# Embedding lookup in the front stage: one-hot products replaced by indirect DMAs from GpSimd

**Profiler page.** The page is one execution under the profiler, slowest core; times in us unless marked ns, Lnnn a source line. Parts: engine busy times, 40 slices in busy tenths (PEclk is TensorE's granted clock), DMA queues, the critical chain, the costliest instruction groups (busy, mean ns, idle before and its releaser), DMA issues. The chain is left out here.

```text
span 847.9 us, 14486 instructions; the slowest of 8 cores (836.5 to 847.9 us)
## 1 busy us (share of the span) xinstructions
PE 796.3 (94%) x4220; PEld 559.0 (66%) x4220; DVE 704.6 (83%) x2020; ACT 658.5 (78%) x1333; POOL 604.5 (71%) x698
## 2 busy tenths in 40 slices
PE   4998778999999999999999999999999999998897
PEld 3983745675767666676767676767576766766565
DVE  3549668999999999999999999999999997756525
ACT  3423278999999999999889999989999999866430
POOL 0425359988888989898879888888888898845210
PEclk9998869999999999999999999999999999999866
DMA  7300000002000200020020002000200000000000
GB/s 184 118 1 1 2 0 1 2 1 100 1 2 1 100 1 1 16 86 0 2 99 2 2 1 100 1 1 2 100 2 1 0 2 2 1 1 1 1 1 13
DMA packets 4474, 20.16 MB, mean 24 GB/s; under 512 B 2192, under 2 KB 2775, under 8 KB 3340
## 3 DMA queue, kind: packets, MB, share of 16 engines
q1 hardware_dynamic: 4396, 19.23, 6.7%
HBM read 18.97 MB, written 0.26 MB: 23 GB/s over the span
## 5 line engine op out<-in xcount | busy, mean ns | idle before, releaser
L954 POOL TENSOR_TENSOR k_wlow<-k_w,k_whigh 128x512 fp32r<-128x512 f32 x384 | 494.1, 1310 | 86.5 <-ACT k_whigh L1227 86.5
L1416 DVE SCALAR_TENSOR_TENSOR k_w<-bank,k_ew 128x512 f32<-128x512 f32 x512 | 344.9, 678 | 22.9 <-PE bank L1036 14.1
L1223 ACT ACTIVATE k_ew<-bank 128x512 f32<-128x512 f32 x512 | 298.7, 597 | 10.0 <-PE bank L1007 7.6
L1227 ACT ACTIVATE k_whigh<-k_w 128x512 fp32r<-128x512 f32 x384 | 242.5, 632 | 41.5 <-DVE k_w L1416 39.1
L1028 PE MATMUL bank<-k_whigh,k_thigh 128*128 128x512 f32 x384 | 215.8, 562 | 4.0 <-ACT k_kvs L1239 3.6
L1007 PE MATMUL bank<-k_pieces,k_sel 128*128 128x512 f16 x512 | 198.2, 388 | 8.5 <-DVE k_w L1416 7.4
L1036 PE MATMUL bank<-k_wlow,k_thigh 128*128 128x512 f32 x384 | 154.8, 403 | 0.2 <-POOL k_wlow L954 0.2
L1033 PE MATMUL bank<-k_whigh,k_tlow 128*128 128x512 f32 x384 | 154.2, 402 | 0.0
L1031 PE MATMUL bank<-k_w,k_table 128*128 128x512 f32 x256 | 133.3, 602 | 0.0
L1007 PEld LDWEIGHTS bank<-k_pieces,k_sel 128*128 128x128 f16 x512 | 53.9, 106 | 92.5 <-issue 46.3
L1028 PEld LDWEIGHTS bank<-k_whigh,k_thigh 128*128 128x128 f32 x384 | 74.7, 195 | 26.6 <-issue 16.6
(11 more groups left out here) (295 smaller groups left out, 1178.7 us busy)
## 6 DMA issues: line engine op xcount, KB each, us to landing
k_table<-in_table SPq DMA_DIRECT2D x8, 2048.0 KB, 7.3
k_sel<-in_pair_sel SPq DMA_DIRECT2D x1, 512.0 KB
bxcx<-in_ssm_bc SPq DMA_DIRECT2D x1, 256.0 KB, 2.7
wk<-in_wq_pk_keys SPq DMA_DIRECT2D x1, 256.0 KB, 10.0
out<-h SPq DMA_DIRECT2D x2, 128.0 KB, 2.0
wtab<-in_w_tables SPq DMA_DIRECT2D x1, 218.2 KB
e_w<-in_w SPq DMA_DIRECT2D x1, 130.0 KB
wq<-in_wq SPq DMA_DIRECT2D x1, 128.0 KB
```

Of the source, the lines that this page charges most:

```text
L954: G.tensor_tensor(wlow[:, r, :], wt[:, r, :], whigh[:, r, :].bitcast(F32), ALU.subtract).then_inc(s["wlow"], 1)
L1223: A.activation(ew[:, g % 4, :], Z[g % 4][:], ACT.Exp).then_inc(s["exp"], 1)
L1227: A.activation(whigh[:, g % RING, :], wt[:, g % RING, :], ACT.Copy).then_inc(s["whigh"], 1)
L1416: V.scalar_tensor_tensor(wt[:, g % RING, :], Z[g % 4][:], -SHIFT, ew[:, g % 4, :], ALU.is_ge, ALU.mult).then_inc(s["weight"], 1)
```

**Starting point.**

| | us |
|---|---|
| median of 3 runs | 841.54 |
| the three runs | 841.24, 841.54, 850.25 |
| the profiled execution's own time | 849.73 |
| its span (slowest core; the others 836.5 to 838.4) | 847.9 |
| PE busy | 796.3 |
| DVE busy | 704.6 |
| ACT busy | 658.5 |
| POOL busy | 604.5 |

**Task.**

```python
combined = jnp.concatenate([E_et[event_type], E_fc[fault_class], E_sc[syscall_class],
                            E_of[opcode_family], E_tt[transition_type], E_rc[result_class]], axis=-1)
z = ternary_linear(combined, W, b)       # scale = mean|W|; W -> clip(round(W/scale), -1, 1) * scale
h = layer_norm(z, gamma, beta)           # (B, 512, 64)
h = h + ssm(layernorm(h))                # two scans, forward and backward
h = h + product_key_memory(layernorm(h)) # 8 heads, top 16 of 4096 keys, causal attention
h = h + window_attention(layernorm(h))
h = h + mixture_of_experts(layernorm(h))
```

**Change tried.** The ids arrive as 128 partitions by 48 (8 tiles of tokens by 6 tables). GpSimd issues 48 indirect DMAs, each of which fetches 128 rows of 16 floats (64 bytes) from one table in HBM into `rows`; a column of ones and zeros pad them to 128. For each batch TensorE transposes four tiles of `rows`, ScalarE copies them out of PSUM, and TensorE multiplies by the weights `wt` (bias included, zero-padded). The one-hots, the spreading of ids, `pick` and `rowtab` go. GpSimd's other work in the stage stands behind the 48 issues in its program. The first table of the memory layer is sent ahead of the constants, and ScalarE's conversion of it moves ahead of the second round of `deviate`. The fills after the key products go from 40 to 12 and those at the end from 36 to 6; the four before the tables go.

```diff
-        wtab = sb("wtab", [EMB + 1, D + 4 * P])
-        wt, tab = wtab[:, 0:D], wtab[:, D:]
+        wt = sb("wt", [P, D])
         tern = sb("tern", [EMB, D])
         ones = sb("ones", [P, P])
         colsum = sb("colsum", [EMB, 4])
-        rowtab = sb("rowtab", [P, 4, D])
         small = sb("small", [P, SMALL])
         prm = small[:, 0:6].rearrange("p (d c) -> p d c", d=2)
-        rowid, sgn, dx = small[:, 6:10], small[:, 10:11], small[0:D, 11:13]
-        multiple = small[:, 13:13 + ANGLES]
-        ids = sb("ids", [6, B, S], I32)
-        ids16 = sb("ids16", [6, B, S], F16)
-        pick = sb("pick", [6, 4, P], F16)
-        off = sb("off", [P, 2, S], F16)
-        hot = sb("hot", [P, 4, B, S])
+        sgn, dx = small[:, 6:7], small[0:D, 7:9]
+        multiple = small[:, 9:9 + ANGLES]
+        ids = sb("ids", [P, NT * TABLES], U32)
+        rows = sb("rows", [P, NT, P])
+        rows_t = sb("rows_t", [P, B, S])
...
-            for dst, src, landed in ((ids[:], "id0", ids_in), (wtab[:], "w_tables", weights_in), (small[:], "small", small_in),
-                                     (pick[:], "pick", pick_in), (bxcx[:], "ssm_bc", ssm_in), (ident[:], "ident", ssm_in),
+            for dst, src, landed in ((ids[:], "id0", ids_in), (wt[:], "w_t", weights_in), (small[:], "small", small_in),
+                                     (bxcx[:], "ssm_bc", ssm_in), (ident[:], "ident", ssm_in),
                                      (ssm["gamma_beta"][:], "gamma_beta", ssm_in), (wk[:], "wq_pk_keys", keys_in)):
                 sp.dma_start(dst, io[src]).then_inc(landed, 16)
+            first = mem["table"][:, 0].rearrange("p t d -> p (t d)")
+            sp.dma_start(first, io["table"][:, 0:JT * P]).then_inc(mem["loaded"][0], 16)
             for dst, src in ((selz32[:], io["tile_sel"]), (causal[:], io["causal"]), (ssm["wq"][:], io["wq"]), (mem["wo"][0:D], io["wo"]),
...
-            for i in range(2):
-                sp.dma_start(mem["table"][:, i].rearrange("p t d -> p (t d)"),
-                             io["table"][:, i * JT * P:(i + 1) * JT * P]).then_inc(mem["loaded"][i], 16)
+            sp.dma_start(mem["table"][:, 1].rearrange("p t d -> p (t d)"), io["table"][:, JT * P:2 * JT * P]).then_inc(mem["loaded"][1], 16)
...
-            def one_hot(i):
-
-                b, chn = i // len(ACT_HOT), ACT_HOT[i % len(ACT_HOT)]
-                act.wait_ge(ids_spread, 4 * b + chn + 1)
-                A.activation(off[:, i % 2], IDS[chn][:], ACT.Abs, bias=rowid[:, chn:chn + 1], scale=-1.0).then_inc(off_ready, 1)
-                act.wait_ge(off_ready, i + 1)
-                A.activation(hot[:, chn, b, :], off[:, i % 2], ACT.Relu, bias=1.0, scale=-1.0).then_inc(hot_act, 1)
-
...
-            act.wait_ge(ids_in, 16)
-            for b in range(B):
-                A.activation(ids16[:, b], ids[:, b], ACT.Copy).then_inc(ids_ready, 1)
             act.wait_ge(decays, 2)
             A.activation(v(R), v(AD), ACT.Exp).then_inc(radius, 1)
             A.activation(ssm["decay"][:], v(AD), ACT.Exp).then_inc(radius, 1)
-            for i in range(len(ACT_HOT)):
-                one_hot(i)
-            act.wait_ge(rowtab_ready, 1)
-            A.activation(rowtab[:], ROWTAB[:, 0:4 * D].rearrange("p (c d) -> p c d", c=4), ACT.Copy).then_inc(rowtab_copied, 1)
-            for i in range(len(ACT_HOT), B * len(ACT_HOT)):
-                one_hot(i)
...
                 A.activation(ssm["skip"][:, d, :], ident[0:D, 0:D], ACT.Copy, scale=dx[:, d:d + 1]).then_inc(parts, 1)
             for b in range(B):
+                act.wait_ge(rows_turned, b + 1)
+                A.activation(rows_t[:, b, :], GATHERED[b][:], ACT.Copy).then_inc(rows_copied, 1)
+            for b in range(B):
                 deviate(nc, k, act, EMBEDDING, b)
             act.wait_ge(coeff, 2)
             for d in range(2):
                 A.activation(g[:, d, 0, :], bx[:, d, 1, :], ACT.Copy, scale=q[:, SCI, d:d + 1]).then_inc(scaled, 1)
                 A.activation(g[:, d, 1, :], bx[:, d, 1, :], ACT.Copy, scale=q[:, SCR, d:d + 1]).then_inc(scaled, 1)
+            act.wait_ge(mem["loaded"][0], 16)
+            raw, high, _ = first_table(0)
+            A.activation(high, raw, ACT.Copy).then_inc(thigh, 1)
...
-            def spread(b):
-
-                if b == 0:
-                    pe.wait_ge(pick_in, 16)
-                pe.wait_ge(ids_ready, b + 1)
-                for chn in range(4):
-                    if b:
-                        if chn in ACT_HOT:
-                            pe.wait_ge(off_ready, ACT_HOT.index(chn) + 1)
-                        else:
-                            pe.wait_ge(hot_dve, 1)
-                    T_.matmul(IDS[chn][:], pick[:, chn, :], ids16[:, b, :], start=True, stop=True).then_inc(ids_spread, 1)
+            def turn_rows(b):
+
+                pe.wait_ge(rows_in[b], TABLES * TT * 16)
+                for t in range(TT):
+                    last = T_.transpose(GATHERED[b][:, t * P:(t + 1) * P], rows[:, b * TT + t, :], ident[:])
+                last.then_inc(rows_turned, 1)
 
             def embed(b):
 
-                pe.wait_ge(hot_dve, b + 1)
-                pe.wait_ge(hot_act, len(ACT_HOT) * (b + 1))
+                pe.wait_ge(rows_copied, b + 1)
                 for t in range(TT):
-                    for chn in range(4):
-                        last = T_.matmul(EMBED[b][:, t * D:(t + 1) * D], hot[:, chn, b, t * P:(t + 1) * P], rowtab[:, chn, :],
-                                         start=(chn == 0), stop=(chn == 3))
+                    last = T_.matmul(EMBED[b][:, t * D:(t + 1) * D], rows_t[:, b, t * P:(t + 1) * P], wt[:], start=True, stop=True)
                 last.then_inc(z_ready, 1)
 
             def fill(n, out):
@@ -386,28 +359,24 @@
             fill(8, 1)
             pe.wait_ge(sums_ready, 1)
             T_.matmul(COL[0:EMB, 0:1], ones[0:EMB, 0:EMB], colsum[:, 0:1], start=True, stop=True).then_inc(mean_ready, 1)
-            spread(0)
-            fill(4, 1)
             pe.wait_ge(tern_ready, 1)
-            for ch in range(4):
-                last = T_.matmul(ROWTAB[:, ch * D:(ch + 1) * D], tab[:, ch * P:(ch + 1) * P], wt, start=True, stop=True)
-            last.then_inc(rowtab_ready, 1)
-            spread(1)
-            pe.wait_ge(rowtab_copied, 1)
+            pe.wait_ge(ssm_in, 3 * 16)
+            pe.wait_ge(padded, 2)
             for b in range(B):
+                turn_rows(b)
                 embed(b)
             pe.wait_ge(keys_in, 16)
             for i in range(2 * H):
                 last = T_.matmul(KEYS[i // H][0:D, (i % H) * NK:(i % H + 1) * NK], wpk[:, i, :], keys[:, i, :],
                                  start=True, stop=True)
             last.then_inc(merged, 1)
-            fill(40, 1)
+            fill(12, 1)
             pe.wait_ge(g_ready, 4)
             for d in range(2):
                 for j in range(2):
                     last = T_.transpose(INW[0:D, (2 * d + j) * P:(2 * d + j + 1) * P], g[:, d, j, :], ident[:])
             last.then_inc(inw_ready, 1)
-            fill(36, 1)
+            fill(6, 1)
...
             G.memset(ones[:], 1.0).then_inc(ones_ready, 1)
+            G.memset(rows[:, :, EMB:EMB + 1], 1.0).then_inc(padded, 1)
+            G.memset(rows[:, :, EMB + 1:], 0.0).then_inc(padded, 1)
+            pool.wait_ge(ids_in, 16)
+            for t in range(NT):
+                for i in range(TABLES):
+                    G.indirect_dma_start(rows[:, t, i * ROW:(i + 1) * ROW], None, io[f"rows{i}"],
+                                         bass.IndirectOffsetOnAxis(ids[:, t * TABLES + i:t * TABLES + i + 1], 0)).then_inc(rows_in[t // TT], 16)
             pool.wait_ge(ssm_in, 3 * 16)
```

More of the change, by code:

```diff
@@ L11 @@
 BF16 = mybir.dt.bfloat16
-I32 = mybir.dt.int32
+U32 = mybir.dt.uint32
 ALU = mybir.AluOpType
@@ L25 @@
 ROUND = 1.5 * 2.0 ** 23
-VOCAB = {0: ((0, 0, 64), (1, 64, 64)), 1: ((2, 0, 128),), 2: ((3, 0, 128),), 3: ((4, 0, 64), (5, 64, 4))}
-ROWS = (128, 128, 128, 68)
+TABLES = 6
+ROW = 16
 EMB = 96
-SMALL = 61
+SMALL = 57
 H = 8
@@ L204, in front @@
     bank, ssm, mem, h, ident = k["bank"], k["ssm"], k["mem"], k["h"], k["ident"]
-    COL, ROWTAB, EMBED, IDS = bank[0], bank[1], bank[2:4], bank[4:8]
+    COL, EMBED, GATHERED = bank[0], bank[2:4], bank[6:8]
     INW, KEYS = bank[0], bank[4:6]
     ANGLES = FINE + S // FINE
-    ACT_HOT = (1, 2, 3)
     with ExitStack() as c:
@@ L247, in front @@
         causal = sb("causal", [P, P])
[L248 to L251, removed]
+        ids_in, weights_in, small_in, ssm_in, keys_in, consts_in = (
+            sem(x) for x in ("ids_in", "weights_in", "small_in", "ssm_in", "keys_in", "consts_in"))
+        ones_ready, sums_ready, mean_ready, tern_ready, padded, rows_turned, rows_copied = (
+            sem(x) for x in ("ones", "sums", "mean", "tern", "padded", "rowsturned", "rowscopied"))
+        rows_in = [sem(f"rows_in{b}") for b in range(B)]
```

(16 more changed lines are left out.)

**After the run.** Run time went up by 3.6%.

| | before | after |
|---|---|---|
| median, us | 841.39 (841.00 to 850.25, 4 runs) | 873.80 (872.30 to 874.65, 4 runs) |
| ratio of the means, 95% interval | | 1.0357 (1.0288 to 1.0426) |
| span of the profiled execution, median of the 8 cores | 838.0 | 868.7 |
| start of the scan stage, us, median of the cores | 60.8 | 88.3 |
| from there to the start of the memory layer | 31.0 | 34.9 |

The kernel became 3.6% slower by the means; by the medians it lost 32.4 us, or 3.9%, as the mean before has the 850.25 us in it. The last three rows are read on each core from VectorE's first instruction of the scan stage (`s_pair`) and of the memory layer (the memset of `k_shift`). The front stage is 27.5 us longer, the scan stage 3.9 us, the rest is unchanged. (That is 31.4 us; the median core's span grew by 30.7, the time of the slowest core by 32.4.)

The account below looks back on a forecast made before the run. GpSimd's 48 serial gathers, then VectorE's chain, were to bound the front stage: start 8, gathers 50, then 4.5 and 15.3, ending near 78 us, 19 later; plus 1 for the clock, 841.5 + 20 = about 861 us, range 849 to 880.

Parts of the forecast that it names:

- VectorE's chain: Front stage, from the statistics of batch 1 to VectorE's end: 15.3 us as before the change, now behind the last gather.
- Where it acts, and the path: Only the front stage changes; it ends with VectorE behind the last gather, near 78 us instead of 59.3; memory layer untouched.
- The price of an issue: GpSimd in the front stage: 1.05 us for each of 48 serial indirect DMAs, 50 us in all.
- Their start: Front stage: the gathers start between 3 and 12 us, taken as 8, and end at about 58.
- Behind the gathers: Front stage: landing of the last gather, four transposes, a copy and four products take about 4.5 us.
- The clock: Scan stage: TensorE, idle during the gathers, may enter at a lower clock; 1 us added.
- The early table: Front stage: sending the first table earlier buys nothing, as its split was already done before the fills ended.
- the front without its fills: Kernel before the change: without fills its front stage would end with VectorE at 51.68 us.
- The way to the other side: Front stage: issues cost 0.62 us, start at 3, end at 33, VectorE at 53; kernel about 835 us; no separate chance.

**Why the prediction held in direction and range, and which terms were mis-sized.**

**Main cause.** The kernel went from 841.4 to 873.8 us because GpSimd issues 48 indirect DMAs one after another, 1.25 us apart, and VectorE's chain of the front stage can't start on batch 1 before the last one has landed. With 24 of them the kernel took 843.8 us, 1.25 us less for each one left out. The other parts of the change by themselves, with the one-hots kept, took 838.4 us, where the kernel before took 842.1 in the same round; so the gathers cost 35.4 us against what they replaced, and the rest of the change gave 3.7 back.

**Where it acts, and the path.** The prediction said that before the change the front stage ended with fills (products of ones that nobody reads), that after it VectorE's chain would end it behind the last gather, and that the memory layer would not change. All three held: from the start of the memory layer to the end the median core takes 746.0 us before and 745.9 after.

**The price of an issue** was put at 1.05 us, from plain issues of the sync queue at 0.62 on average and 1.24 at most. It measured 1.25 us from one to the next (0.95 of them busy), the top of those rows. 48 issues took 59.9 us instead of 50.4, which is 9.5 us more. The estimate was carried over from another engine's issues, and the reason given for its height, 128 addresses to make, was wrong: with 64 rows per gather an issue took 0.91 us instead of 0.95 and the kernel 873.6 us.

By the Trainium skill's DMA: Bandwidth & Descriptors, "Anatomy of one DMA — SWDGE (gpsimd) path", descriptor generation is small, and many descriptors can be emitted before their number shows. The two sizes agree on the second half (0.04 us for 64 rows), but what stands on GpSimd for each DMA is not small here, 0.95 us busy and 0.30 us between.

**Their start** was put at 8 us and was 2.94, as the ids landed 1.9 us after their issue. That took 5 us back, so that one error hid half of the other.

**Behind the gathers** 4.5 us were foreseen and 6.0 came: 2.2 from the end of the last issue to the first transpose, 1.1 for transposes, 0.6 for the copy, 2.0 for the products, at a granted clock of 0.50. With TensorE kept busy by unread products, at 1.00, the four transposes took 0.66 us and the first batch's products 1.10, so the clock made most of this difference.

**VectorE's chain** was carried over at 15.3 us and took 18.2. Two additions of 4 columns took 0.87 and 2.37 us instead of 0.17 each. The first stood beside GpSimd's angle products, which had been pushed behind the gathers; the second, the greater part, beside GpSimd's split of the first table (`k_tlow`), which the earlier load and conversion of that table brought there. Without these additions the chain took 16.1 us on the quicker of the chip's two dies (cores 0 to 3 and 4 to 7). The prediction carried the chain over without asking what would now run next to it.

**The clock** was put at 1 us. The scan stage took 34.9 us instead of 31.0 by the medians of the cores: TensorE had been granted 0.50 to 0.59 of its clock in the front, and on core 3 still 0.50 in the first 21 us of the scan stage, where it was busy nearly without a pause. With unread products all through the front, the scan stage was back at 31.0 us on two cores of the undisturbed die (32.4 and 33.5 on its others; the other die ran late in the front and isn't read); with 24 and 12 such products behind the gathers instead of 12 and 6, at 31.0 to 32.1 us on all cores. The prediction had put it down to TensorE idling while the gathers run. But with the one-hots kept and only the other parts of the change made, the scan stage took 34.2 us, so 3.2 of the 3.9 us come with those parts, gathers or not; that of them it is the cut fills follows from the run with 24 and 12 fills put back.

The sum on core 2: 9.5 - 5.1 + 1.5 + 2.9 for these terms, and 0.9 for rounding and the step to the next stage, put the start of the scan stage at 87.7 instead of 78 us. With 3 us more in the scan stage that is 12.7 us above 861, and 873.8 was measured. That it closes to 0.1 us is in part luck: the forecast was built on a core whose scan stage began at 59.65 us, 1.2 before the median core, and core 2 took 749.3 us from the memory layer on, 3.4 more than the median core. The time lay inside the range of 849 to 880 us, but the loss was 32.4 us where 20 had been forecast.

**The early table** was said to buy nothing, since its split had been done before the fills ended, and the front without its fills was said to end with VectorE at 51.68 us. Both leave out what the fills had covered. In the kernel before, the first table was split behind VectorE's chain (core 1):

```profile
52.27 1.48 ACT L351 ACTIVATE k_thigh<-k_table 128x1536 fp32r<-128x1536 f32 x1
53.83 3.44 POOL L462 TENSOR_TENSOR k_tlow<-k_table,k_thigh 128x1536 fp32r<-128x1536 f32 x1 [16.68 <-ACT k_thigh L351]
```

GpSimd was done with it at 57.27 us, 5.6 us after VectorE and 2.0 before the last fill. With the fills cut and the table left where it was, this split would have ended the stage, some 5 us later (an estimate from these rows). The early table was run only together with the cut fills, so its own share isn't measured. In that run it brought GpSimd's `k_tlow` beside VectorE's addition (1.72 us instead of 0.17).

**The way to the other side** that the prediction gave, gathers that start at 3 us and end at 33 for a kernel of 835 us, was right on the start and wrong on the price of an issue. It was too low as well: with 24 gathers left out, the last issue ended at 32.8 us and the kernel still took 843.8, as VectorE then ended at 57.0 us instead of 53 and the scan stage took 32.9 us by the median instead of 31.0.

**What to carry to other kernels.**

Price gathers by the number of issues, about 1.2 us of GpSimd each, with 64 rows as with 128, and set the total against the whole stretch that they feed: 48 issues are 60 us, where the one-hot products that they replaced took 14 us of TensorE. Half as many would only have drawn level here (843.8 us against 842.1). When work is moved, look at what it will run beside. When unread products are cut, look at what they had covered at the end of their stage, and at the clock of the stage behind. A part of a change can gain (3.7 us here) while the whole loses; run it alone before it is given up.

**What the runs showed of the hardware that was not expected.**

In each profiled execution with gathers, one die fell behind the other in the front, not always the same one (cores 4 to 7 in the changed kernel, 0 to 3 in the others). In the changed kernel the trace has 267 to 342 landings of DMAs recorded on each of cores 4 to 7 and 1,254 to 1,256 on the others, and VectorE's statistics of batch 1 start there at 70.4 to 73.1 us instead of 67.1 to 68.9. On core 5 TensorE's products stand apart with nothing to wait for, and at 73 us this ends:

```profile
67.25 3.25 PE L370 MATMUL bank<-wk 32*64 32x64 f32 x28
...
70.91 0.26 PE L370 MATMUL bank<-wk 32*64 32x64 f32 x1 [0.42 <-issue]
...
72.36 0.26 PE L370 MATMUL bank<-wk 32*64 32x64 f32 x1 [1.20 <-issue]
...
73.50 4.34 PE L356 MATMUL bank<-ones 128*128 128x128 f32 x24
```

With unread products all through the gathers, TensorE on the disturbed die took one instruction about every 1.46 us from 18 to 73 us (core 1), then a new one every 0.12 us:

```profile
42.40 0.29 PEld L356 LDWEIGHTS bank<-ones 128*128 128x128 f32 x1 [2.62 <-issue]
43.86 0.37 PE L356 MATMUL bank<-ones 128*128 128x128 f32 x1 [2.54 <-issue]
...
72.98 16.49 PE L356 MATMUL bank<-ones 128*128 128x128 f32 x134 [1.81 <-issue]
```

Kernels without gathers had the same number of records on all cores (471 or 472 landings) and no such die. What holds these engines, the gathers' semaphore traffic or the recording of it, stays open; no run tells them apart. It matters: it hid gains of about 2 us (the additions taken out) behind the slower die, and with unread products all through the gathers it made the kernel 43 us longer (917.2 us against 873.8).
